# Recurrent block of a four-layer attention stack: one GpSimd addition moved one slot later, and one projection ahead of the decay

### What does this kernel compute?

```python
xa = _ln(x, ln1_w, ln1_b)
sx = shifted(xa) - xa                                   # previous token minus this one
xxx = jnp.tanh((xa + sx * maa_x) @ maa_w1).reshape(b, l, 5, DM)
xxx = jnp.einsum('blfd,fde->blfe', xxx, maa_w2)
xm = xa[:, :, None] + sx[:, :, None] * (maa_stack + xxx)   # the five mixes m0..m4
xk, xw, xv, xr, xg = (xm[:, :, j] for j in range(5))
w = jnp.exp(-jnp.exp(time_decay + jnp.tanh(xw @ td_w1) @ td_w2))
r, k, v = xr @ Wr.T, xk @ Wk.T, xv @ Wv.T
g = jax.nn.silu(xg @ Wg.T)
def step(s, rkvw):                                      # over the 128 tokens
    a = k_t[..., :, None] * v_t[..., None, :]
    out = jnp.einsum('bhi,bhij->bhj', r_t, u * a + s)
    s = a + w_t[..., :, None] * s
    return s, out
x1 = x + group_norm(out) * g @ Wo.T
xc = _ln(x1, ln2_w, ln2_b)                              # then a feed-forward part:
return x1 + sigmoid(xr2 @ Wfr.T) * (square(relu(xk2 @ Wfk.T)) @ Wfv.T)
```

### What was edited?

"k0y" (the second half of k's first two chunks) changes places with "td" (the decay's first product): it is now in slot 9, and td in slot 10, ahead of o1. So the ring's order is gn, gn, o0, k0, td, o1 where it was gn, gn, o0, td, o1, k0. GpSimd's two additions that end the first half of mixes m2 and m3 leave the step "b0" of slot 12 and become a step of their own, "b0 sum", the first in slot 13, which means behind GpSimd's scan work of slot 13. The other engines do nothing in that step. The additions themselves are the same.

```diff
         [("f", "gate"), ("p", "k0x")],
-        [("f", "o0"), ("p", "td")],
-        [("f", "o1"), ("p", "k0y")],
+        [("f", "o0"), ("p", "k0y")],
+        [("p", "td"), ("f", "o1")],
         [("p", "w"), ("f", "stats"), ("p", "k1x")],
         [("p", "k1y"), ("f", "whiten"), ("p", "b0")],
-        [("f", "n2"), ("p", "b1")],
+        [("p", "b0 sum"), ("f", "n2"), ("p", "b1")],
         [("p", "m4"), ("f", "shift"), ("p", "r0")],
...
     def fills(kind, step):
-        if step[-1] == "x" or step in ("x2", "stats", "whiten", "shift", "uk", "first") or step[:3] == "gn_":
+        if step[-1] == "x" or step in ("b0 sum", "x2", "stats", "whiten", "shift", "uk", "first") or step[:3] == "gn_":
             return []
...
             # TensorE; ScalarE and VectorE likewise
             def project(i, par, s):
+                if s == "b0 sum":
+                    return
...
             # GpSimd
-                elif s[0] in PAIRS or s == "m4":
+                elif s[0] in PAIRS and s != "b0" or s == "m4":
                     for name, h in [("m4", 0), ("m4", 1)] if s == "m4" else [(m, int(s[1])) for m in PAIRS[s[0]]]:
                         j = int(name[1])
                         pool.wait_ge(*R_.out(i, name, h))
```

More of the change, by code:

```diff
@@ L1164, in project @@
             def project(i, par, s):
-                if s[-1] == "x":
+                if s[-1] == "x" or s == "b0 sum":
                     return
```

### Where does the old version spend its time?

How to read it: one execution, slowest core, us unless ns; L and a number is a source line. 1 busy time by engine, 2 the same in 40 slices (tenths; PEclk the granted TensorE clock), 3 DMA queues, 4 the chain that set the end, 5 groups by cost and what they waited for, 6 DMA issues and landing times. The chain is left out here.

```text
span 4536.3 us, 78914 instructions
## 1 busy us (share of the span) xinstructions
PE 4181.0 (92%) x30432; PEld 2555.1 (56%) x30432; DVE 2301.8 (51%) x2689; ACT 1501.9 (33%) x2558; POOL 1418.3 (31%) x1181
## 2 busy tenths in 40 slices
PE   7999999995889999999999998689999999999998
PEld 5666666662566666666666665344454444544443
DVE  4565656663466666666666665253333333433330
ACT  2545454553233333334333333112122222212220
POOL 2333333331454445444444443021111111111110
PEclk9999999997889999999999998899999999999999
DMA  3112121112100000100000100210000000000000
GB/s 98 59 58 69 54 65 57 64 42 85 60 16 25 25 25 27 35 26 25 25 25 25 34 15 10 99 73 1 29 1 29 18 12 29 1 29 1 29 10 10
DMA packets 102633, 161.24 MB, mean 36 GB/s; under 512 B 17232, under 2 KB 34768, under 8 KB 101808
## 3 DMA queue, kind: packets, MB, share of 16 engines
q1 hardware_dynamic: 102320, 156.39, 10.1%
HBM read 106.00 MB, written 41.94 MB: 33 GB/s over the span
## 5 line engine op out<-in xcount | busy, mean ns | idle before, releaser
L1375 DVE COPY_PREDICATED b_A<-b_mask,b_pS 128x2048 f32<-128x2048 uint32 x128 | 458.1, 3579 | 213.9 <-PE b_pS L1102 213.4
L1761 PE MATMUL c_pR<-c_xT,c_fc_w 128*128 128x512 f32 x1024 | 460.3, 597 | 7.3 <-PEq L1666 2.4
L1827 PE MATMUL c_pR<-c_proj_w,c_fcT 128*128 128x512 f32 x1024 | 459.5, 597 | 7.5 <-ACTq L1666 3.8
L695 POOL TENSOR_TENSOR a_S<-a_S,a_negmax 128x2048 f32<-128x2048 f32 x64 | 231.1, 3610 | 560.3 <-DVE a_negmax L629 560.3
L1102 PE MATMUL b_pS<-b_R,b_kT 32*128 32x128 f32 x7168 | 274.0, 290 | 80.8 <-POOL b_kT L1532 34.9
L1528 POOL TENSOR_TENSOR b_R<-b_R,b_Wh 128x512 f32<-128x512 f32 x192 | 226.3, 1178 | 376.9 <-PE b_pS L1102 376.5
L1978 POOL TENSOR_TENSOR c_S<-c_S,c_negmax 128x1024 f32<-128x1024 f32 x64 | 121.4, 1897 | 701.3 <-DVE c_negmax L1925 701.3
L1951 DVE TENSOR_TENSOR c_res<-c_res,c_pR 128x512 f32<-128x512 f32 x128 | 88.0, 687 | 482.8 <-PE c_pR L1827 449.4
L1761 PEld LDWEIGHTS c_pR<-c_xT,c_fc_w 128*128 128x128 f32 x1024 | 192.2, 191 | 245.8 <-issue 242.0
L1102 PEld LDWEIGHTS b_pS<-b_R,b_kT 32*128 32x128 f32 x7168 | 230.1, 191 | 171.5 <-issue 91.7
L1827 PEld LDWEIGHTS c_pR<-c_proj_w,c_fcT 128*128 128x128 f32 x1024 | 189.7, 190 | 238.4 <-issue 228.0
(11 more groups left out here) (224 smaller groups left out, 8012.0 us busy)
## 6 DMA issues: line engine op xcount, KB each, us to landing
a_c<-ctx SPq DMA_DIRECT2D x16, 512.0 KB, 3.7
a_x<-x SPq DMA_DIRECT2D x16, 512.0 KB, 4.7
a_kexp<-a_kT SPq DMA_DIRECT2D x512, 16.0 KB, 1.8
a_xl<-x SPq DMA_DIRECT2D x32, 256.0 KB, 2.6
a_cl<-ctx SPq DMA_DIRECT2D x32, 256.0 KB, 2.9
mid_x<-a_xl SPq DMA_DIRECT2D x32, 256.0 KB, 2.9
mid_wy<-a_wy SPq DMA_DIRECT2D x32, 256.0 KB, 2.1
b_x1g<-mid_x SPq DMA_DIRECT2D x16, 512.0 KB, 4.1
```

Source lines behind the costliest of these rows:

```text
L695: nc.gpsimd.tensor_tensor(S[n % 2][:, :, :], S[n % 2][:, :, :], negmax[n % 2][:, :].unsqueeze(2).to_broadcast([P, RH, T]), ALU.add)\
L1375: nc.vector.copy_predicated(A[:, :, :].rearrange("p q (n two h) -> p q n two h", two=2, h=h)[:, :, :, 1, :], masks[h][:, :].bitcast(U32).r ...
L1761: mm = nc.tensor.matmul(bank, w[:, c, at * P:at * P + P], src[:, c, :], start=(c == 0), stop=(c == KC - 1))
L1827: mm = nc.tensor.matmul(bank, fcT[part % 2][:, m, g * T:g * T + T], proj_w[:, KC * part + m, :], start=(m == 0), stop=(m == KC - 1))
```

### How fast was the old version?

| | before |
|---|---|
| median of 3 runs | 4543.06 us |
| the profiled execution, its own time | 4538.07 us |
| its span in the trace | 4536.3 us |
| TensorE busy | 4181.0 us (92%) |
| VectorE busy | 2301.8 us (51%) |
| ScalarE busy | 1501.9 us (33%) |
| GpSimd busy | 1418.3 us (31%) |
| mean granted TensorE clock | 0.966 of full speed |
| recurrent block, one steady turn | about 98 us |

### What was expected?

TensorE was taken to set the pace in the recurrent block, a steady turn taking about 98 us. The terms summed to 10 + 27 + 25 = 62 us saved, so 4481 us, range 4462 to 4513 us.

### Did it help?

New time over old: 0.9872, so faster.

The changed kernel takes 4485.75 us (median of 4 runs, 4485.44 to 4487.84); the kernel before, run beside it, 4543.14 us. The ratio is 0.9872, 95% interval 0.9858 to 0.9887: 57 us faster, where 62 were forecast. (The change moves two of GpSimd's additions, one pair; its title counts them as one.) The pair of profiled executions that the traces come from differs by a little less, 52.6 us of span (4536.3 to 4483.7 us).

A forecast was written before the change was run, and what follows sets the result against it.

The forecast's parts named there:

- The first term, k0's bank: Slot 8: k0, in a bank VectorE emptied before, starts near 2267.7 instead of 2268.45; 0.75 us a turn, some 10 us.
- The second term, the additions behind the decay products: Slot 14: its scores stop waiting 2.10 us for GpSimd, ScalarE's copy then holds them; 1.8 us a turn, 27 us.
- The third term, the clock: Behind slot 14's wait: granted clock, 0.64 and 0.66 for 9.8 us, stays up; about 1.7 us a turn, 25 us.
- The condition: Behind slot 14's wait: if the granted clock falls all the same, the kernel takes about 4506 us.
- The strongest way to the other side: GpSimd's four additions hold slot 15's scores or r0 for 3 us a turn: near 4555 us; slower by over 0.2%: 0.03.

### Why was the prediction right, and where it was not?

The kernel became 57 us faster (4543.14 to 4485.75 us; 62 were forecast), and the main cause is GpSimd's two additions: with them alone behind its decay products the kernel took 4504.74 us, 39 us less. A turn has 18 slots; in each turn the scores that open slot 14 waited 2.10 us for those products; now they wait 0.43 us, for ScalarE, and slot 13, which ends with that wait, is 3.84 us long instead of 5.51. Behind the scores, slot 14 holds m4 (the matmuls of the fifth mix) and then r0 (the first half of r's projection).

*The first term, k0's bank: right.* It said that k0 (the first half of k's projection) would wait for GpSimd's addition instead of ScalarE's drain and gain 0.75 us a turn, 10 us in all. Slot 8 went from 4.55 to 3.79 us, 0.76 us in 14 turns; with the order alone changed the kernel was 13 us faster. That td and o1 cost nothing by changing places was right too: slots 9 and 10 take 13.1 us either way.

*The second term, the additions behind the decay products: right.* It said 1.8 us a turn, until ScalarE's copy of the scores holds the slot. Slot 13 lost 1.67 us and that copy is what ends the rest of the wait; 15 turns make 25 us, 27 were forecast.

*The third term, the clock: the step that failed.* It said that with most of the wait gone the granted clock would stay up behind the scores, for 1.7 us a turn or 25 us. It still fell to half in 11 of 13 steady turns, only at a later point of the work and for a shorter time: m4, which took 3.41 us with the clock down, takes 2.04 us, but r0 still takes 5.26 to 5.41 us where 3.72 are possible. The reason is the other sentence that failed, that the delayed additions end before r0 needs them. Their end was forecast well, about 3.9 us after the scores of slot 14 begin, where 3.73 were measured; but r0 had come nearer, since m4 at full clock is done 3.16 us after the scores begin. So r0 waits 0.71 us for the last of the four additions.

With this wait the clock fell in 11 of 13 turns, and without it in 2 of 13. With the order of the mixes m2 and m3 exchanged, so that r0 waits for nothing, r0 took 3.72 us in 11 of 13 turns and the kernel 4464.8 us; with r0 starting no earlier but the wait filled by two useless matmuls, r0 took 3.62 us in 11 of 13 turns and the kernel 4471.54 us. In the two turns that are left in each, the clock fell before r0 began, so the wait is not the only thing that can bring it down.

So the changed slot 14 is 9.19 us instead of 9.79. The clock's price in it was 3.06 us before (9.79 against the 6.73 of the kernel in which r0 waits for nothing); it is 1.69 now in the turns where the clock falls (9.19 against 7.50 in those where it does not), so 1.37 us are gained, and the new wait takes 0.77 (7.50 against 6.73). The term was also mis-sized: the rows before had m4's stretch at a clock of 0.64 as well as r0's at 0.66, and the 1.7 us are about what r0's alone loses.

*The condition* that was added to the sum, about 4506 us if the clock falls all the same, failed too: the clock did fall, and the kernel still took 4485.75 us. A fall that lasts a shorter time was not thought of.

*Luck.* That the forecast came out within 5 us of the measured time is in part luck. Of the profiled pair's 52.6 us, 10.6 come from slot 8 (14 times 0.76) and 25 from slot 13 (15 times 1.67), close to the 10 and 27 forecast. The 17 that are left stand where 25 were forecast for the clock, and only 9.8 of them are slot 14's in the 13 steady turns. The other 7 come nearly all from the first two turns, whose granted clock averaged 0.93 in the changed execution and 0.89 in the one before; no run shows why.

*The strongest way to the other side* had the right place, four additions in a row holding r0, at 3 us a turn. The wait itself was 0.71 us; with the fall of the clock that goes with it, slot 14 is 2.46 us longer than without it (9.19 against 6.73). That did not eat the gain, because the clock's price before had been larger still.

The clock gate: TensorE was idle 0.71 us ahead of r0, after a gap of 0.43 us ahead of the scores, and the granted clock fell in that idle time or within the first 1.0 us of r0. The Trainium skill's page "TensorE: Matmul & The Clock Gate" (Part 1, "The HAM clock gate") says that the gate goes by how busy TensorE has been recently, and that the window it looks at runs free, without being reset when a kernel starts. The traces agree with the first: filling the wait kept the clock up. They are in line with the second: two turns of the changed kernel whose matmuls start at the same distances within 0.04 us, with the same waits of 0.42 to 0.43 and 0.71 us, had r0 at 5.26 us in one and at 3.72 us in the other.

What stays open: the two parts alone give 52 us, the whole 57. The difference is within the intervals. In the profiled executions nearly all of what the parts lack lies in slot 14, whose length goes with the clock; why the clock falls for longer in some turns than in others, and why the first two turns differ between the kernels, no run shows.

### What carries over to other kernels?

On an engine that works through a list in order, put what the critical engine waits for (here the decay products) ahead of what it needs later (the additions), and then check the new queue for its own last member: the one addition that r0 needed stood at the end of four, though nothing demanded it. Price a wait of TensorE not only by its length but by the matmuls behind it: with 0.71 us of waiting the clock fell in or just after it, in 11 of 13 turns, and r0 then took some 1.7 us more (5.40 instead of 3.72). Where a buffer ring decides who waits for whom, a step's place in the list is also the choice of the drain that it waits for.

### What did the runs show of the hardware that was not expected?

More work made the kernel faster: two useless matmuls a turn, 1.13 us in the trace, brought the median from 4485.75 to 4471.54 us, because TensorE did not stand still for 0.71 us. (By the ratios to the kernel before it is 8 us, with intervals that overlap; in the profiled executions the 13 steady turns lost 13.7 us.) And the same instructions, waiting in the same places for nearly as long, meet a fall of the clock in some turns and not in others: slot 14 took 7.50, 9.18 or 10.37 us in one and the same execution, with the additions alone.
